# Output projection inside attention, expert rows scattered straight to the output, three staged weight tiles

## The edit

1. The output projection moves into the attention of the last pair. w_o is loaded (float32, converted by the DMA) at the start of that phase, into the place of the second W2 tile, whose own first load moves to the start of the expert stage. A job "O" multiplies one chunk by one half of w_o; VectorE adds its sum to the chunk's rows of x. The first 12 chunks are spread over the units of the last three tiles of queries, the last 4 come after the last unit. The sum x + A is stored to DRAM.
2. Sorting also scatters, for each row, its index and its score (meta). For each expert block the rows of x + A are gathered by index, VectorE computes PSUM times score plus these rows, and an indirect DMA scatters the result to the output. The store in sorted order and the close are gone.
3. The first two tiles of W1 and the first of W2 get a second buffer each (two of them in the space of the attention's output, free by then). GpSimd issues the loads for block b + 2 into them at the start of block b, and VectorE copies each into the tile that PE reads, once for every block, after block b has read it.
4. The splitting of b2 and the load of the first block's rows move into the attention, and the sorted rows get two buffers.

```diff
+        o0, o1 = tend[28] + LAG + 3, tend[31] + 1
+        its = [("O", tc, dn, a) for tc in range(12) for dn in range(2) for a in range(4)]
+        for i, it in enumerate(its):
+            self.slots[o0 + i * (o1 - o0) // len(its)].items.append(it)
+        for tc in range(12, NCH):
+            self.slots[tend[31] + LAG + 3].items += [("O", tc, dn, a) for dn in range(2) for a in range(4)]
+        for tc in range(NYO):
+            self.slots[u0 + per * (NPAIR - 1) + 2].items.append(("oload", tc))
...
+        self.slots[b + 24].items.append(("mscatter",))
+        self.slots[b + 60].items.append(("mload",))
...
+        for tc in range(NCH):
+            its = self.slots[end_slot[("O", tc, 1)]].items
+            i = its.index(("O", tc, 1, 3)) + 1
+            its[i:i] = [("ostore", tc)] + ([("oload", tc + NYO)] if tc + NYO < NCH else [])
...
     W2S = [pool[:, (4 + q) * 8192:(5 + q) * 8192] for q in range(2)]
+    WOB = pool[:, 40960:49152]
     YSV = [pool[:, 49152 + i * 2 * D:49152 + (i + 1) * 2 * D].bitcast(F32) for i in range(2)]
...
+        YO = [YSV[0], YSV[1], rmsb[:]]
...
+                        elif it[0] == "mscatter":
+                            w.wait_ge(s_slot, 1)
+                            w.wait_ge(s_mf, 16)
+                            for ch in range(NCH):
+                                g_.indirect_dma_start(
+                                    meta_sp[:, :], IndirectOffsetOnAxis(slot_i[:, ch:ch + 1], 0),
+                                    mt[:, ch, :], None).then_inc(s_ms, 16)
...
                 for i in range(4):
                     w.wait_ge(s_xsc[i], 16 * (NCH // 4))
+                w.wait_ge(s_b2, B2_STEPS)
+                g_.dma_start(WOB, w_o_in).then_inc(s_wol, 16)
                 for q in range(4):
                     g_.indirect_dma_start(W1S[q], None, w1qb[:, :],
                                           IndirectOffsetOnAxis(wi32[:, q * NB:q * NB + 1], 0),
                                           bounds_check=last_row, oob_is_err=False).then_inc(s_gw1[q], 16)
                 last_half = g_.to_reg(NE * 1024 - 1)
-                for q in range(2):
-                    for h in range(2):
-                        g_.indirect_dma_start(W2S[q][:, h * 4096:(h + 1) * 4096], None, w2q[:, :],
-                                              IndirectOffsetOnAxis(wh32[h][:, q * NB:q * NB + 1], 0),
-                                              bounds_check=last_half, oob_is_err=False).then_inc(s_gw2[q][h], 16)
+                for h in range(2):
+                    g_.indirect_dma_start(W2S[0][:, h * 4096:(h + 1) * 4096], None, w2q[:, :],
+                                          IndirectOffsetOnAxis(wh32[h][:, 0:1], 0),
+                                          bounds_check=last_half, oob_is_err=False).then_inc(s_gw2[0][h], 16)
...
+                        elif it[0] == "oload":
+                            tc = it[1]
+                            w.wait_ge(s_qk, P.per * (NPAIR - 1))
+                            w.wait_ge(s_pj, P.fin[P.use_last[NG * (NPAIR - 1) - 1]] + 1)
+                            if tc >= NYO:
+                                w.wait_ge(s_os[tc % NYO], 16 * (tc // NYO))
+                            sy.dma_start(YO[tc % NYO], own_rows(x_str, tc)).then_inc(s_ox[tc % NYO], 16)
+                        elif it[0] == "ostore":
+                            tc = it[1]
+                            w.wait_ge(s_pjev, P.nth[("O", tc, 1)])
+                            sy.dma_start(xa_sp[tc * 128:(tc + 1) * 128, :], YO[tc % NYO]).then_inc(s_os[tc % NYO], 16)
...
+                    elif kind == "O":
+                        w.wait_ge(s_wol, 16)
+                        w.wait_ge(s_pjev, P.nth[("T", NPAIR - 1, p // 4)])
+                        for cd in (2 * a, 2 * a + 1):
+                            ins = t.matmul(ps[:], OT[:, cd * TOWN + p * 128:cd * TOWN + (p + 1) * 128],
+                                           WOB[:, cd * D + g * 512:cd * D + (g + 1) * 512],
+                                           start=(cd == 0), stop=(cd == 7))
...
+                    elif kind == "O":
+                        w.wait_ge(s_ox[p % NYO], 16 * (p // NYO + 1))
+                        yo = YO[p % NYO][:, g * 512:(g + 1) * 512]
+                        ins = v.tensor_tensor(yo, yo, ps[:], ALU.add)
...
+                    v.tensor_copy(slot_i[:], slotf[:])
+                    v.tensor_copy(mt[:, :, 0:1].squeeze(2), rtf[:, RTF_T:RTF_T + 16])
+                    v.tensor_copy(mt[:].bitcast(F32)[:, :, 1:2].squeeze(2), sc16[:]).then_inc(s_slot, 1)
...
+        xsr = [xsr0, Em(nc.sbuf_tensor("mxr1", [128, D], BF16))]
+        SG = [OT[:, 0:8192], OT[:, 8192:16384], Em(nc.sbuf_tensor("mstage", [128, 8192], BF16))[:]]
+        MAIN = [w1s[0], w1s[1], w2s[0]]
...
+                for b in range(1, NB):
+                    if b >= 2:
+                        sy.wait_ge(s_xtp, b - 1)
+                    sy.dma_start(xsr[b % 2][:], xsort_sp[128 * b:128 * (b + 1), :]).then_inc(s_xt[b % 2], 16)
...
+                def bias1(b):
                     if b >= 2:
                         g_.wait_ge(s_silu, 32 * (b - 1))
                     g_.indirect_dma_start(b1blk[b % 2][:], None, b1r[:, :],
                                           IndirectOffsetOnAxis(b1i32[:, b:b + 1], 0)).then_inc(s_gb1[b % 2], 16)
-                    for kind, q in ((1, 0), (1, 1), (2, 0), (1, 2), (2, 1), (1, 3), (2, 2), (2, 3)):
-                        if b == 0 and (kind == 1 or q < 2):
-                            continue
-                        at = IndirectOffsetOnAxis(wi32[:, q * NB + b:q * NB + b + 1], 0)
-                        if kind == 1:
-                            if b >= 1:
-                                g_.wait_ge(s_h, 32 * (b - 1) + 8 * (q + 1))
-                            g_.indirect_dma_start(w1s[q], None, w1qb[:, :], at, bounds_check=last_row,
-                                                  oob_is_err=False).then_inc(s_gw1[q], 16)
-                        else:
-                            for h in range(2):
-                                if b >= 1:
-                                    g_.wait_ge(s_w2d, 8 * (b - 1) + 2 * q + h + 1)
-                                at = IndirectOffsetOnAxis(wh32[h][:, q * NB + b:q * NB + b + 1], 0)
-                                g_.indirect_dma_start(w2s[q][:, h * 4096:(h + 1) * 4096], None, w2q[:, :], at,
-                                                      bounds_check=last_half,
-                                                      oob_is_err=False).then_inc(s_gw2[q][h], 16)
-                g_.wait_ge(s_h, 32 * NB)
+
+                def layer1(b, q):
+                    if b >= 1:
+                        g_.wait_ge(s_h, 32 * (b - 1) + 8 * (q + 1))
+                    g_.indirect_dma_start(w1s[q], None, w1qb[:, :],
+                                          IndirectOffsetOnAxis(wi32[:, q * NB + b:q * NB + b + 1], 0),
+                                          bounds_check=last_row, oob_is_err=False).then_inc(s_gw1[q], 16)
+
+                def layer2(b, q):
+                    for h in range(2):
+                        if b >= 1:
+                            g_.wait_ge(s_w2d, 8 * (b - 1) + 2 * q + h + 1)
+                        g_.indirect_dma_start(w2s[q][:, h * 4096:(h + 1) * 4096], None, w2q[:, :],
+                                              IndirectOffsetOnAxis(wh32[h][:, q * NB + b:q * NB + b + 1], 0),
+                                              bounds_check=last_half, oob_is_err=False).then_inc(s_gw2[q][h], 16)
+
+                def staged1(b, q):
+                    at = ws32[:, q:q + 1] if b == 1 else wi32[:, q * NB + b:q * NB + b + 1]
+                    if b >= 2:
+                        g_.wait_ge(s_cp, 3 * (b - 2) + q + 1)
+                    g_.indirect_dma_start(SG[q], None, w1qb[:, :], IndirectOffsetOnAxis(at, 0),
+                                          bounds_check=last_row, oob_is_err=False).then_inc(s_gs[q], 16)
+
+                def staged2(b):
+                    if b >= 2:
+                        g_.wait_ge(s_cp, 3 * (b - 2) + 3)
+                    for h in range(2):
+                        at = ws32[:, 2 + h:3 + h] if b == 1 else wh32[h][:, b:b + 1]
+                        g_.indirect_dma_start(SG[2][:, h * 4096:(h + 1) * 4096], None, w2q[:, :],
+                                              IndirectOffsetOnAxis(at, 0),
+                                              bounds_check=last_half, oob_is_err=False).then_inc(s_gs[2], 16)
+
+                def attn_rows(b):
+                    if b >= 2:
+                        g_.wait_ge(s_ost[b % 2], 16 * (b // 2))
+                    g_.indirect_dma_start(ysv[b % 2], None, xa_sp[:, :],
+                                          IndirectOffsetOnAxis(meta[:, b, 0:1], 0),
+                                          bounds_check=last_own, oob_is_err=False).then_inc(s_xg[b % 2], 16)
+
+                def rows_out(b):
```

(111 more changed lines are left out.)

128 lines of the change are left out of this document (48 added, 80 removed).

## The program it belongs to

```python
xn = layernorm(x)
# attention, 16 heads of 64, causal inside each batch row
q, k, v = split(xn @ w_qkv)                # w_qkv 1024 x 3072
attn = softmax(mask(q @ k.T / 32)) @ v
A = attn @ w_o                             # w_o 1024 x 1024
# experts: 8 of them, one for each row
xr = xn * rsqrt(mean(xn * xn) + 1e-6) * rms_w
scores = softmax(xr @ gate_w.T)
e, s = argmax(scores), max(scores)
Y = (silu(xr @ W1[e] + b1[e]) @ W2[e] + b2[e]) * s   # W1 1024 x 4096, W2 4096 x 1024
out = x + A + Y
```

## Where the time went without the edit

| what | value |
|---|---|
| median of 3 runs | 2593.02 us (2583.61 to 2630.45) |
| profiled execution | 2595.78 us, span 2594.2 us on its slowest core (core 3) |
| spans of the 8 cores | 2531.0 to 2594.2 us, mean granted clock 0.944 to 0.955 |
| PE (TensorE) busy | 2187.2 us, 84% |
| ACT (ScalarE) busy | 1456.8 us, 56% |
| DVE (VectorE) busy | 700.3 us, 27% |
| POOL (GpSimd) busy | 400.2 us, 15% |
| moved by the core's DMA queues | 436.90 MB, mean 168 GB/s |
| attention ends, expert blocks begin | about 1620 us |
| last expert block taken out of PSUM | 2516.7 us |

### One profiled run, no edit

One profiled execution on the slowest core, in us unless ns is written; L12 is line 12 of the kernel. 1 busy time (PEld: TensorE's weight loads), 2 busy tenths in 40 slices (PEclk: granted clock), 3 DMA queues, 4 the chain that ended last, 5 costly groups with the idle time before them and its releaser, 6 DMA issues. The chain is left out here.

```text
span 2594.2 us, 67264 instructions; the slowest of 8 cores (2531.0 to 2594.2 us)
## 1 busy us (share of the span) xinstructions
PE 2187.2 (84%) x26536; PEld 1463.0 (56%) x26536; DVE 700.3 (27%) x1795; ACT 1456.8 (56%) x1989; POOL 400.2 (15%) x472
## 2 busy tenths in 40 slices
PE   2768888888998999999999886988779778779997
PEld 2555655555665656666666544755446555556653
DVE  3446515445435313232242212000000000000006
ACT  3556787676776877888888897322223222223320
POOL 0000000000000210000000101333223223223321
PEclk9889999999999999999999998999889989889998
DMA  6545599988776999887777432298885898872119
GB/s 170 166 152 179 149 160 161 211 210 193 177 165 162 229 197 184 166 186 169 178 174 168 151 75 41 61 242 210 214 190 150 199 225 233 200 152 49 32 53 353
DMA packets 111830, 436.90 MB, mean 168 GB/s; under 512 B 36128, under 2 KB 36880, under 8 KB 84776
## 3 DMA queue, kind: packets, MB, share of 16 engines
q0 software_dynamic: 63792, 222.80, 44.3%
q1 hardware_dynamic: 47736, 209.80, 25.7%
HBM read 900.91 MB, written 118.75 MB: 393 GB/s over the span
## 5 line engine op out<-in xcount | busy, mean ns | idle before, releaser
L634 ACT ACTIVATE apt<-pss 128x1024 bf16<-128x1024 f32 (+1 forms) x1120 | 1096.4, 1010 | 293.9 <-PE pss L511 239.0
L1072 ACT ACTIVATE mhs<-mph,mb 128x128 bf16<-128x128 f32 x736 | 247.5, 368 | 648.5 <-PE mph L1001 586.7
L1001 PE MATMUL mph<-mxt,pool 128*128 128x128 bf16 x5888 | 385.8, 228 | 72.7 <-ACT mhs L1072 46.9
L1001 PEld LDWEIGHTS mph<-mxt,pool 128*128 128x128 bf16 x5888 | 365.2, 103 | 104.2 <-issue 88.6
L564 PE MATMUL psj<-pool 128*128 128x128 bf16 x4096 | 315.2, 226 | 46.2 <-ACT pool L655 24.0
L556 PE MATMUL psj<-pool 128*128 128x512 bf16 x1024 | 297.4, 389 | 34.2 <-DVE pool L698 11.2
L564 PEld LDWEIGHTS psj<-pool 128*128 128x128 bf16 x4096 | 243.6, 101 | 132.4 <-issue 131.6
L398 POOL DMA_DIRECT2D w1qb<-w1q x128 | 68.1, 532 | 1246.6 <-PE pso L530 1246.3
L530 PE MATMUL pso<-avp,apt 128*128 128x65 bf16 x4352 | 230.3, 195 | 20.6 <-issue 11.8
L1021 PE MATMUL mpy<-mw,mhs 128*128 128x512 bf16 x736 | 189.6, 417 | 67.0 <-DMA mw<-w2q,mwh 64.0
L511 PE MATMUL pss<-aqt,akt 64*128 64x512 bf16 (+3 forms) x1280 | 218.7, 357 | 29.7 <-ACT apt L634 28.9
(11 more groups left out here) (125 smaller groups left out, 1518.8 us busy)
## 6 DMA issues: line engine op xcount, KB each, us to landing
pool<-xnt_sp SPq DMA_DIRECT2D x96, 1024.0 KB, 8.6
w1qb<-w1q POOLq DMA_DIRECT2D x128, 512.0 KB, 8.5
pool<-x_str SPq DMA_DIRECT2D x96, 512.0 KB, 4.6
xnt_sp<-pool SPq DMA_DIRECT2D x16, 1024.0 KB, 7.1
ysort_sp<-pool SPq DMA_DIRECT2D x23, 512.0 KB
out<-pool SPq DMA_DIRECT2D x16, 512.0 KB
pool<-wp POOLq DMA_DIRECT2D x8, 768.0 KB, 16.4
xsort_sp<-OT SPq DMA_DIRECT2D x23, 256.0 KB, 9.3
```

The costliest lines, as they stand in the source:

```text
L634: s.activation(PT[u % NPT][:].rearrange("p (h q) -> p h q", h=2)[:, :, 0:n], ps_s[u % 2][:].rearrange("p (h q) -> p h q", h=2)[:, :, 0:n], ...
L1001: ins = t.matmul(ps_h[nh % 4][:, 0:128], w1s[q][:, dc * 1024 + ffc * 128:dc * 1024 + ffc * 128 + 128], xsT[b % 2][:, dc * 128:(dc + 1) * 128],
L1072: s.activation(hsl[q][:, ffc * 128:(ffc + 1) * 128], ps_h[nh % 4][:, 0:128], AF.Silu, bias=b1blk[b % 2][:, q * 8 + ffc:q * 8 + ffc + 1]).t ...
```

## A guess before measuring

Three stretches were taken to matter: the last pair's attention, the 23 expert blocks and the close. 2594 - 68 + 25 - 75 = 2476 us in the profile, 2475 us for the time, 8 times in 10 between 2430 and 2525.

## Timing with the edit

Change in run time: +3.1%.

The kernel after took 2676.97 us (median of 4 executions, 2654.91 to 2785.29), the kernel before 2592.68 us (2583.61 to 2630.45): a ratio of 1.0309 with a 95% interval of [1.0205, 1.0412]. It is slower. In the profiled execution cores 0 to 3 spanned 2573.8 to 2594.3 us and cores 4 to 7 spanned 2648.2 to 2684.6 us, at nearly the same granted clock (0.930 to 0.940 and 0.928 to 0.934). Cores 4 to 7 were behind in every execution taken together with this profile; in the later ones it was cores 0 to 3. Ratios compare undisturbed executions alone, and two later profiles have a die at a lower granted clock (0.82 in one, 0.91 in the other), of which only the other die is read.

A forecast was written before the change was run, and what follows sets the result against it.

The forecast's parts named there:

- 68 us saved by removing the close: Kernel end, joining the two results: 77 us behind the last expert block give way to one 9 us scatter, 68 us saved.
- 25 us lost by the projection: Last pair's attention: 192 matmuls (44 us) partly fit PE's room of some 30 us, 64 more (14.5 us) exposed; 25 us lost.
- 75 us saved in the expert blocks: 23 expert blocks: 65 us from weights fetched a block earlier plus 10 us from a higher clock.
- so I take 65 us saved: Expert blocks: three of eight weight tiles fetched a block earlier cover more than the 12 us wait per expert change; 65 us saved.
- 10 us from the clock: Expert blocks: a higher clock where PE no longer stops for weights, 10 us more saved.
- The moves by VectorE lie off PE's path: Expert blocks: 66 copies of at most 5.5 us each, 16 us in a block of about 38, off PE's path.
- The way to end on the other side: Expert blocks and last pair: loads stay the limit, 86 us of waits stay, last pair grows 50 us; 2575 us, within 2% chance 0.06.

The follow-up runs named there:

- without the needless load: Kernel after, but VectorE fills the second buffers from block 0's tiles, so block 1's staged loads skip where the expert is the same: 2680.83 us, ratio 1.028.

## Afterwards

### Why the prediction was wrong

2475 us with a range of 2430 to 2525 were forecast and 2677 us measured; the direction was wrong too. The prediction had three terms, 68 us saved by removing the close, 25 us lost by the projection, 75 us saved in the expert blocks, and nothing for the new small transfers or for the rows gathered and scattered by each block.

**The main cause of the slowdown is the indirect scatter of each block's result from GpSimd's queue, and the second one is the row index and score that it needs.** Replacing only the result's scatter by a plain store from SyncE took the ratio to the old kernel from 1.0309 (first measurement) to 1.0135, some 45 us of 2600; beside the new kernel on one chip, executions took 2620 to 2630 us against 2676 and 2681 us, and the middle of the die that was behind ended 39 to 57 us earlier. ScalarE, which sat idle with its input ready for 93 to 245 us in all on each core of that die, did so for 32 to 57 us with the plain store, and GpSimd's waits for the scatter to land fell from 145 to 2 us on one core. The 16 scatters and one load of 8-byte elements held the fourth pair of heads up: it took 207 to 215 us with them (202 to 217 us in later profiles), 179 to 186 us without, 178 to 188 us in the old kernel. With the gather plain too and the small elements left out the ratio was 1.0005.

Step by step:

- *"In their place stands one scatter of the last block, which I put at 9 us: 68 us saved."* Right: 10.5 us lie behind the last result in place of 77.5 us, 67 us saved. What was left out is that the same scatter stands behind each of the 22 other blocks as well, in the queue that feeds the weights.
- *The projection costs 25 us.* About right on cores 0 to 3, too low on the others. The last pair went from 136 to 148 us on core 0 (12 us) and from 128 to 131 us up to 148 to 151 us on cores 4 to 7 (20 us), and the 64 matmuls of the last four chunks took 15.3 us in a row: 28 us on core 0, some 35 us on cores 4 to 7. Pairs five to seven, in which no projection runs, added 4 to 9 us between them (cores 3 and 0).
- *The first block was not looked at.* From the last exponential to the first result it lost 45 us. 15 us are the projection's last four chunks, and 25 us are the time by which the first result came earlier once the second buffers were taken out. The first loads for them are made whatever the expert of block 1, and VectorE takes the first result out behind them. Filling the buffers from block 0's weights instead gave 15 of the 25 us back.
- *"so I take 65 us saved"*, and 10 us from the clock. This is the step of the sum that failed. The 85.7 us of PE waits for weights were read as what there was to win and seven changes of expert as the places where it stood. The distances between results tell it better: on core 7 of the old kernel a plain block took 29 to 30 us and one at a change up to 56 us, while an expert of two blocks took 86 us. With 6 of 16 MB fetched a block earlier it took 86 us again, as 43 + 43. The loads were issued earlier, but PE did not wait less for weights: 120 us (67.9 + 32.3 + 19.3) on core 7 of the old kernel, 140 us (76.7 + 63.7) on core 0 of the new one, neither of them with a late engine to speak of. That the loads of the expert before were still under way then is argued, not shown: in the old kernel the transfer engines were busy for 0.90 of one stretch of 86 us at a change and for 0.60 and 0.62 of the next two. Where ScalarE was not late, the 22 blocks became 11 us shorter on average (cores 4 to 7: 831, 840, 823 and 815 us before; 811, 802, 832 and 821 us with the new structure and the small scatters spread) and 22 us shorter (cores 0 to 3 of the first measurement: 842, 841, 853 and 865 us before; 824, 828, 830 and 831 us after), not 75. The clock did not rise either: 0.944 to 0.955 before, 0.928 to 0.940 after.
- *The moves by VectorE lie off PE's path.* Right, once the first block is past: 2.29 us each.
- *The way to end on the other side* was put at 2575 us, with the loads as the limit, the moves and scatters delaying them, and a last pair grown by 50 us. Its first half, that the waits stay, is near to what was seen (11 to 22 us won). It named the scatters, but priced them at nothing beyond those waits, and the small elements not at all; these two made the kernel slower. The delay did not come as it was thought to: where ScalarE was not late, GpSimd's waits for the scatter, 154 to 174 us, cost the blocks nothing (802 to 832 us with them, 805 to 848 us with both row transfers plain).

That the second buffers are worth nothing does not follow. With them taken out of the new kernel, cores 4 to 7 took 902 to 920 us for the 22 blocks against 802 to 832 us: there the gather's wait for the scatter (392 us on GpSimd on one core) makes PE wait longer for weights, 184 us. They pay for a cost that the same change brought in.

Open: why ScalarE starts late. It had nothing to wait for that the trace shows; in the stop looked at, PE's groups were finished at 2260.1 us and ScalarE sat idle 8.40 and 6.51 us behind that. The stops fell on one die, cores 4 to 7 in the first measurement and cores 0 to 3 in the later ones (in one run on cores 4 and 5 as well). They shrank with the scatter but did not vanish: 32 to 57 us with the plain store, 21 to 148 us in the run without the small elements. That the scatter's removal lessens them is shown; the path by which it acts is not. The plain store changed three things at once, the queue, the order of the rows and what the queue of the weights waits for, and no run tells them apart. Part of its gain, 8 to 18 us on two cores, lies ahead of the first expert block and is not explained. Nor was it measured how the 26 us of the fourth pair split between the scatters and the load of the small elements.

### What to carry to other kernels

Before an indirect store is put on the queue that feeds the weights, try it on another queue: here a plain store of the same bytes from SyncE took some 45 us off the kernel. Lay time per block out (distances between like events) before pricing a prefetch; 85.7 us of waits in PE's rows understated what the changes of expert cost (seven times up to 27 us) and overstated what earlier issue could win (11 to 22 us). Compare like cores: the slowest core of two kernels can be on different dies, and here that hid that half of the cores had become faster in their blocks. Keep small tables out of DRAM round trips in 8-byte elements, and look at the first pass of a new pipeline by itself.

### What the runs showed of the hardware

- 8-byte elements cost far more than their bytes: 16 indirect scatters of 128 such elements with the load of 2944 of them held attention up by some 26 us, and with the scatters one at a time, four units apart, by more still (237 to 247 us for a pair that takes 185 us).
- ScalarE can sit idle up to 11.5 us with its input ready and no row that explains it (up to 18.8 us without the needless load), in nearly all runs on the cores of one die only. 38 such waits made 173.9 us on one core, with nearly the same clock on both dies (0.936 and 0.931). In the first profile none of them overlapped one of VectorE's 2.29 us moves.
- GpSimd's issue of an indirect transfer, 0.99 us as a rule, took 5.22 us beside two moves of VectorE (timeline of the kernel after, core 3):

```profile
1734.15 4.48 DVE L1226 COPY pool<-OT 128x8192 bf16<-128x8192 bf16 x2
...
1734.28 5.22 POOL L1072 DMA_INDIRECT mstage<-w2q,mwh  x1 [0.27 <-issue]
```

The Trainium skill (SBUF — State Buffer, SBUF: two separate sides) says that GpSimd cannot write its descriptors while VectorE holds the port pair that the two share, and is free again only when that instruction ends. By that rule the issue would end just after the moves, and the trace agrees: the moves end at 1738.63 us, the issue at 1739.50 us. Another issue, beside the single move that ends at 1743.25 us, took 3.09 us and ended at 1744.12 us, 0.87 us behind it as well.
